# A transformer layer on eight cores: bank, order and buffer changes around seven places where one engine hands over to another

### What does this kernel compute?

```python
def layer_norm(x, g, b):            # g, b of the inputs; without them in the outer norms
    mu = mean(x); var = mean((x - mu) ** 2)
    return (x - mu) * rsqrt(var + 1e-5) * g + b

def linear_attn(q, k, v):           # 4 heads of 256
    q = softmax(q * 256 ** -0.25, axis=-1)       # over a head's columns
    k = softmax(k * 256 ** -0.25, axis=-2)       # over the 4096 tokens
    return einsum('bhnd,bhde->bhne', q, einsum('bhnd,bhne->bhde', k, v))

# x: (4, 4096, 1024) f32; D = 1024, FF = 4096, HIDDEN = 3072
def attn_block(x):
    h = layer_norm(x, ln1_g, ln1_b)
    x = x + linear_attn(h @ wq, h @ wk, h @ wv) @ wo + bo
    h = layer_norm(x, ln2_g, ln2_b)
    x = x + gelu_tanh(h @ w_ff1 + b_ff1) @ w_ff2 + b_ff2
    return x @ w_d + b_d

def ffn(x):                         # w_gate, w_up, w_down are int32 in -127..127, times 1/127
    return (silu(x @ wg.T) * (x @ wu.T)) @ wd.T

x = layernorm(x + attn_block(x))
x = layernorm(x + ffn(x))           # the output
```

### What does the change do?

Seven places are changed together. Three slots instead of two hold the rows that are added after W_d. The eight last FF2 tiles and the first eight W_d tiles use PSUM pairs one further in the rotation. The tiles of the last whole-width second products (FF2's fourth, the gated FFN's second) are computed one column half after the other, each with its own signal and its own addition. Half of the scaling of unit 4 (tiles 16 to 19 of the first norm) goes from VectorE to ScalarE. On ScalarE the scaling of the first four tiles of LN2 stands behind tiles 11 to 14, not 6, 8, 10 and 12. GpSimd asks for FF1's first weights after the attention's tile 6 and for FF2's first weights after its tile 15, without a wait for the transpose of row 14. At the end the statistics of tail tile 0 go to ScalarE, GpSimd norms row 14, and VectorE and ScalarE norm one half each of row 15. The diff is cut to these places; what is left out are the matching semaphore lists.

```diff
--- before.py
+++ after.py
@@ -106,7 +106,7 @@
     GB = [at("GB%d" % k, 4096, BF16, oG + 8 * KB * k) for k in range(2)]
     qn = at("qn", 2048, BF16, oXA)
     Sbc = at("Sbc", 1024, F32, oXA + 4 * KB)
-    xsD = at("xsD", 2048, F32, oXA)
+    xsD = [at("xsD%d" % k, 1024, F32, o) for k, o in enumerate((oXA, oXA + 4 * KB, oS2))]
     acc = at("acc", 1024, F32, oBI)
     BI = at("BI", 1024, F32, oBI)
     x2b = at("x2b", 3072, BF16, oS2 + 8 * KB)
@@ -255,7 +256,7 @@
     def fadds(f, n):
 
         if f[0] == "b":
-            return [f[1:3]] if f[3] == 1 else []
+            return [f[1:]]
         return [f + (0,), f + (1,)] if n == 1 else [f]
 
     def fdone(k, t):
@@ -276,8 +277,8 @@
     TAIL = list(range(7))
     tpair = [2, 5, 0, 2, 5, 0, 2]
     LASTB = (5, 6, 7, 4)
-    ASTAT = (1, 3, 5)
-    DSTAT = (0, 2, 4)
+    ASTAT = (0, 1, 3, 5)
+    DSTAT = (2, 4)
 
     STAT = {(4, 2): 0, (4, 3): 1, (5, 0): 2, (5, 1): 3, (5, 2): 4, (5, 3): 5, (6, 0): 6, (6, 1): 7}
@@ -327,9 +328,9 @@
     for t in range(4):
         spair[3, t] = 0
 
-    fpair = [(2 * t) % 3 for t in range(8)]
+    fpair = [(2 * t + 1) % 3 for t in range(8)]
     for t in range(16):
-        wpair[t] = (2 * t + 1) % 3 if t < 8 else t % 2
+        wpair[t] = (2 * t + 2) % 3 if t < 8 else t % 2
     pk = 15
     for n in range(2):
         for t in range(4):
@@ -702,21 +703,19 @@
                               start=start and c == 0, stop=stop and c == 3)
             return mm
 
-        def half_second(n, tile, part):
-
-            if part == 0:
-                take(0, 1)
+        def half_second(n, tile, hf):
+
+            take(hf)
             pe.wait_ge(*w_in("wn0" if n >= 16 else "f2_0"))
-            for hc in range(4 * part, 4 * part + 4):
+            for hc in range(8):
                 pe.wait_ge(*(v_g.at((n - 16, hc)) if n >= 16 else a_ge.at((n, hc))))
-                for hf in range(2):
-                    mm = e.matmul(bank(hf),
-                                  GB[n % 2][:, hc * 512 + tile * 128:hc * 512 + tile * 128 + 128],
-                                  S[0 if n >= 16 else 1][:, hc * 1024 + hf * 512:hc * 1024 + hf * 512 + 512],
-                                  start=(hc == 0), stop=(hc == 7))
-            if part == 1:
-                mm.then_inc(*p_s((n, tile)))
-                free[0] = free[1] = v_r.at((n, tile))
+                mm = e.matmul(bank(hf),
+                              GB[n % 2][:, hc * 512 + tile * 128:hc * 512 + tile * 128 + 128],
+                              S[0 if n >= 16 else 1][:, hc * 1024 + hf * 512:
+                                                     hc * 1024 + hf * 512 + 512],
+                              start=(hc == 0), stop=(hc == 7))
+            mm.then_inc(*p_s((n, tile, hf)))
+            free[hf] = v_r.at((n, tile, hf))
 
         def down(f):
             if f[0] == "b":
@@ -1117,14 +1116,13 @@
         def down(f):
 
             if f[0] == "b":
-                if f[3] == 1:
-                    second(f[1], f[2])
+                half_second(*f[1:])
                 return
             k, t = f[1], f[2]
             i, b = 8 * upair(k) + t, tpair[t] if k == LU else 0
             ve.wait_ge(*p_s.at(f))
             if k == 0:
-                ve.wait_ge(*v_r.at((16 + i // 4, i % 4)))
+                ve.wait_ge(*v_r.at((16, i) if i < 4 else (17, i % 4, 1)))
             elif k == 4:
                 ve.wait_ge(*g_xr.at(i))
             else:
@@ -1139,6 +1137,14 @@
                 e.scalar_tensor_tensor(rrow(i), bank(b, 2), S127 * S127, rrow(i), ALU.mult,
                                        ALU.add).then_inc(*v_r(f))
 
+        def half_second(n, tile, hf):
+
+            i = 4 * (n % 4) + tile
+            r = rrow(i)[:, hf * 512:hf * 512 + 512]
+            ve.wait_ge(*p_s.at((n, tile, hf)))
+            ve.wait_ge(*(g_b2.at(i) if n < 4 else g_xr.at(i)))
+            e.tensor_tensor(r, r, bank(hf), ALU.add).then_inc(*v_r((n, tile, hf)))
+
         def ff_add(f):
 
             k, t = f[1], f[2]
@@ -1147,14 +1153,17 @@
             if len(f) == 4:
                 cols = slice(f[3] * 512, f[3] * 512 + 512)
             ve.wait_ge(*p_s.at(f))
-            ve.wait_ge(*v_r.at((i // 4, i % 4) if k in (0, 6) else fdone(k - 1, t)))
+            if k in (0, 6):
+                ve.wait_ge(*v_r.at((i // 4, i % 4) if i < 12 else (3, i % 4, 1)))
+            else:
+                ve.wait_ge(*v_r.at(fdone(k - 1, t)))
             e.tensor_tensor(rrow(i)[:, cols], rrow(i)[:, cols], bank(b, 2)[:, cols],
                             ALU.add).then_inc(*v_r(f))
 
         def ff_adds(f, n):
             for x in fadds(f, n):
                 if f[0] == "b":
-                    second(*x)
+                    half_second(*x)
                 else:
                     ff_add(x)
@@ -1294,15 +1303,11 @@
             ve.wait_ge(*v_lb.at(3))
             o = 24 * (78 % 8)
             e.bn_aggr(ln[:, o + 12:o + 14], l4[:, 0:24]).then_inc(*v_ag(78))
-            r = rrow(14)[:, 0:512]
-            ve.wait_ge(*a_t.at("sh"))
-            e.tensor_scalar(r, r, l4[:, 28:29], l4[:, 29:30],
-                            ALU.mult, ALU.add).then_inc(*v_end(14))
+            neg_mean(78)
             ve.wait_ge(*a_rs.at(78))
-            for k in range(2):
-                r = r15[:, k * 512:(k + 1) * 512]
-                e.tensor_scalar(r, r, lcol(78, MU), lcol(78, RS),
-                                ALU.subtract, ALU.mult).then_inc(*v_end("y%d" % k))
+            r = r15[:, 0:512]
+            e.tensor_scalar(r, r, lcol(78, MU), lcol(78, RS),
+                            ALU.subtract, ALU.mult).then_inc(*v_end(0))
 
         stats_x(0)
         norm_x(0)
@@ -1330,7 +1335,7 @@
                 if i % 4 == 3:
                     scale_x(i // 4 + 1, 3)
             elif i >= 11 and i % 4 == 3:
-                for f in range(4):
+                for f in range(2 if i == 15 else 0, 4):
                     scale_x(i // 4 + 1, f)
             if i >= 11:
                 if i + 5 < 32:
@@ -1468,6 +1473,14 @@
                 e.activation(htc(j, c), htc(j, c), AF.Identity,
                              bias=pcol(B1, c), scale=pcol(G1, c)).then_inc(*a_ht((j, c)))
 
+        def scale_unit4(f):
+            for j in range(16, 20):
+                ac.wait_ge(*x_turn(j).at(j))
+            for c in (2 * f, 2 * f + 1):
+                r = HT[0][:, c * 512:c * 512 + 512]
+                op = e.activation(r, r, AF.Identity, bias=pcol(B1, c), scale=pcol(G1, c))
+            op.then_inc(*a_ht(("u4", f)))
+
         kq = [0]
 
         def exp_quarter(i, q):
@@ -1660,12 +1673,14 @@
                          bias=pcol(CEPS, 0)).then_inc(*a_ln(L))
             ac.wait_ge(*a_ln.at(L))
             e.activation(lcol(L, RS), lcol(L, TMP), AF.Exp, scale=-0.5).then_inc(*a_rs(L))
-            r = rrow(14)[:, 512:1024]
-            ac.wait_ge(*a_t.at("sh"))
-            e.activation(r, r, AF.Identity, bias=l4[:, 29:30],
-                         scale=l4[:, 28:29]).then_inc(*a_t("y"))
-            ac.wait_ge(*a_t.at("y"))
-            e.dma_start(y_d[14 * 128:15 * 128, 512:1024], r).then_inc(*d_y2(0))
+            shift(L)
+            r = rrow(15)[:, 512:1024]
+            ac.wait_ge(*v_lb.at(3))
+            ac.wait_ge(*a_sh.at(L))
+            e.activation(r, r, AF.Identity, bias=lcol(L, SH),
+                         scale=lcol(L, RS)).then_inc(*a_t("y1"))
+            ac.wait_ge(*a_t.at("y1"))
+            e.dma_start(y_d[15 * 128:16 * 128, 512:1024], r).then_inc(*d_y2(0))
 
         e.dma_start(pv[:, :], pv_d[:, 0:130]).then_inc(*d_pv(0))
         ac.wait_ge(*d_pv.at(0))
@@ -1685,6 +1700,9 @@
             if 8 <= i < 11:
                 rstd(2 * i - 5)
             exp_tile(i)
+            if i == 15:
+                for f in range(2):
+                    scale_unit4(f)
             if 9 <= i < 12:
                 g_first(i - 9)
             if 8 <= i < 11:
@@ -1704,9 +1722,9 @@
             cw(h)
         for i in range(16):
             attn_ln(i)
-            if i in (6, 8, 10, 12):
-                scale_h2(0, i - 6)
-                scale_h2(0, i - 5)
+            if 11 <= i < 15:
+                scale_h2(0, 2 * i - 22)
+                scale_h2(0, 2 * i - 21)
         for c in range(4):
             scale_h2(1, c)
         for hc in range(8):
@@ -1786,7 +1804,7 @@
             e.tensor_tensor(rrow(i), rrow(i), BI[:, :], ALU.add).then_inc(*g_b2(i))
 
         def add_bd(i):
-            gp.wait_ge(*d_xd[i % 2].at(i))
+            gp.wait_ge(*d_xd[i % 3].at(i))
             gp.wait_ge(*d_bd.at(0))
             e.tensor_tensor(xd(i), xd(i), BI[:, :], ALU.add).then_inc(*g_xd(i))
@@ -1863,11 +1881,11 @@
             add_bo(i)
         gp.wait_ge(*p_cw.at(7))
         gp.wait_ge(*d_row[15].at("xc"))
-        load(2, f1_d, 0, "f1_0")
         for i in range(10, 16):
             add_bo(i)
+        gp.wait_ge(*p_o.at(6))
+        load(2, f1_d, 0, "f1_0")
         gp.wait_ge(*p_o.at(15))
```

(74 more changed lines are left out.)

### What does the profiler show before the change?

How to read it: one execution, slowest core, us unless ns; L and a number is a source line. 1 busy time by engine, 2 the same in 40 slices (tenths; PEclk the granted TensorE clock), 3 DMA queues, 4 the chain that set the end, 5 groups by cost and what they waited for, 6 DMA issues and landing times.

```text
span 1349.5 us, 18665 instructions; the slowest of 8 cores (1337.6 to 1349.5 us)
## 1 busy us (share of the span) xinstructions
PE 1299.9 (96%) x6089; PEld 595.3 (44%) x6204; DVE 905.9 (67%) x1208; ACT 447.1 (33%) x792; POOL 684.3 (51%) x502
## 2 busy tenths in 40 slices
PE   5999999999999999999999998999999999999995
PEld 4444444445444444444444443444444444444442
DVE  5756775256833147877777767654678888987777
ACT  4722333122773212222222335431221222343223
POOL 0024441206466324545355416537587888877852
PEclk9999999999999999999999999999999999999998
DMA  9774543196775403633943559954022222233203
GB/s 202 180 147 98 101 96 65 31 198 212 137 98 91 71 0 48 109 64 63 163 88 63 100 135 187 216 145 155 0 94 94 94 94 94 94 120 107 86 32 125
DMA packets 141758, 145.00 MB, mean 107 GB/s; under 512 B 93280, under 2 KB 126304, under 8 KB 137696
## 3 DMA queue, kind: packets, MB, share of 16 engines
q1 hardware_dynamic: 125296, 97.34, 27.8%
q0 software_dynamic: 16080, 46.14, 19.7%
q10 hardware_dynamic: 288, 0.33, 0.1%
HBM read 152.70 MB, written 8.39 MB: 119 GB/s over the span
## 4 chain that ended last, share of the span: by engine, by line
PE 85%; DMA 6%; DVE 5%; issue 2%; ACT 1%; SPq 1%; POOL 0%; DVEq 0%; ACTq 0%; POOLq 0%
PE PS L701 28%; PE PS L739 11%; PE PS L731 9%; PE PS L531 6%; PE PS L560 5%; PE PS L658 4%; PE PS L691 4%; PE PS L629 4%; PE PS L545 3%; PE PS L673 2%; PE PS L713 2%; PE PS L573 2%; PE PS L644 2%; DMA S<-wff 2%; DMA xsA<-xkv 2%
## 5 line engine op out<-in xcount | busy, mean ns | idle before, releaser
L739 PE MATMUL PS<-F,GB 128*128 128x512 bf16 x751 | 179.8, 379 | 2.8 <-DVE R L1151 1.8
L1151 DVE TENSOR_TENSOR R<-R,PS 128x1024 f32<-128x1024 f32 (+1 forms) x118 | 118.3, 1017 | 58.1 <-PE PS L739 57.7
L731 PE MATMUL PS<-WN,GB 128*128 128x512 bf16 x565 | 135.2, 379 | 0.6
L1820 POOL TENSOR_TENSOR FX<-F 128x512 bf16<-128x512 bf16 x24 | 27.6, 1151 | 189.7 <-DMA F<-wff 102.1
L1775 POOL TENSOR_TENSOR acc<-acc,Ering 128x1024 f32<-128x1024 f32 x31 | 66.1, 2133 | 113.5 <-ACT Ering L1485 111.1
L739 PEld LDWEIGHTS PS<-F,GB 128*128 128x128 bf16 x768 | 71.6, 97 | 98.6 <-issue 23.8
L531 PE MATMUL PS<-S,HT 128*128 128x512 bf16 x448 | 103.0, 383 | 2.6 <-DVE HT L1030 2.6
L1603 ACT ACTIVATE qc<-PS 128x1024 f32<-128x1024 f32 x40 | 40.9, 1023 | 169.9 <-PE PS L701 169.8
L1139 DVE SCALAR_TENSOR_TENSOR R<-PS,R 128x1024 f32<-128x1024 f32 x75 | 91.5, 1221 | 5.2 <-PE PS L846 1.1
L1257 DVE TENSOR_TENSOR R<-R,PS 128x1024 f32<-128x1024 f32 x24 | 29.3, 1222 | 87.7 <-PE PS L658 83.8
L731 PEld LDWEIGHTS PS<-WN,GB 128*128 128x128 bf16 x576 | 54.7, 98 | 69.6 <-issue 10.1
(11 more groups left out here) (198 smaller groups left out, 2641.5 us busy)
## 6 DMA issues: line engine op xcount, KB each, us to landing
F<-wff POOLq DMA_DIRECT2D x24, 1024.0 KB, 13.5
WG<-wgT SPq DMA_DIRECT2D x10, 1024.0 KB, 7.8
WU<-wuT SPq DMA_DIRECT2D x10, 1024.0 KB, 10.1
WN<-wdT SPq DMA_DIRECT2D x10, 1024.0 KB, 5.2
xsA<-xkv SPq DMA_DIRECT2D x16, 512.0 KB, 6.3
xsB<-xkv SPq DMA_DIRECT2D x16, 512.0 KB, 4.3
R<-xkv SPq DMA_DIRECT2D x16, 512.0 KB, 10.3
xsD<-xkv SPq DMA_DIRECT2D x16, 512.0 KB, 4.3
```

Of the source, the lines that this page charges most:

```text
L731: mm = e.matmul(bank(hf), gtile(k, hc, t), WN[k % 2][:, hc * 1024 + hf * 512:hc * 1024 + hf * 512 + 512], start=(hc == 0), stop=(hc == 3))
L739: mm = e.matmul(bank(b), gtile(k, hc, t), F2[k % 2][:, hc * 1024 + hf * 512:hc * 1024 + hf * 512 + 512], start=(hc == 0), stop=(hc == 3))
L1151: e.tensor_tensor(rrow(i)[:, cols], rrow(i)[:, cols], bank(b, 2)[:, cols], ALU.add).then_inc(*v_r(f))
```

### What were the times without the change?

| | us |
|---|---|
| median of 3 runs (lowest, highest) | 1348.51 (1346.75, 1357.02) |
| profiled execution, its own time | 1351.04 |
| span of its slowest core (core 6); of all eight | 1349.5; 1337.6 to 1349.5 |
| TensorE busy | 1299.9 (96%) |
| VectorE / GpSimd / ScalarE busy | 905.9 (67%) / 684.3 (51%) / 447.1 (33%) |
| DMA, mean over the span | 107 GB/s |
| statistics of one tile on VectorE in the tail, two halves | 0.69 and 0.68 |
| last VectorE instruction ends / span ends | 1345.87 / 1349.5 |

### Did it help?

New time over old: 1.0046, so close to no change.

The change makes the kernel a little slower: 1359.32 us (median of ten runs, 1356.66 to 1508.19) against 1354.01 us for the kernel before beside it. The ratio is 1.0046, with a 95% interval of 1.0028 to 1.0065. The highest time is that of an execution in which the cores of one die ran at a lower clock; such executions stay in the medians and ranges and are left out of the ratios and of the counts of cores. The profiled execution took 1356.66 us and the span of its slowest core is 1355.1 us.

A forecast was written before the change was run, and what follows sets the result against it. TensorE, busy 96% of the span, was taken as the bound. Gains of 5.4 + 2.9 + 1.4 + 0.7 + 1.5 + 2.2 = 14.1 us on core 6, taken as 12 us, gave 1336.5 us, range 1329 to 1346.

The forecast's parts named there:

- FF2 starts 9 us earlier, so 2.6 + 1.75 us goes: At FF2's start: the earlier first load ends TensorE's 2.6 us wait and 1.75 us of slow matmuls after it.
- three residual slots: At the W_d additions: a load follows four tiles behind an addition, not three, so 5.4 us goes.
- half of unit 4's scaling on ScalarE: At unit 4 of the first norm: shared scaling still leaves about 1.5 of 4.4 us, a gain of 2.9 us.
- column halves: At the whole-tile additions of the last whole-width second products: TensorE's wait goes, a gain of 1.4 us.
- other banks for the last FF2 tiles: Around the last GELU, which ends at 795.8 us: only 0.7 of 1.8 us is gained.
- ScalarE's later LN2 scaling: At FF1's start: the last two scalings stand behind tile 14's normalisation, a new TensorE wait of 2.2 us.
- end, from the first tail matmul to the end of the span: At the kernel's end: one tile's statistics leave a VectorE that works without a pause, an estimated gain of 1.5 us.
- The forecast's own way to the other side: At FF1: weights asked for about 25 us later arrive behind the transposes, stall some 15 us; time about 1353 us.

### Why was the prediction wrong?

**Main cause.** The forecast was a gain of 12 us; the kernel became 0.46% slower. The change takes away a wait of GpSimd for the transpose of row 14 that stood ahead of FF2's weight load. It held back not only the load but also sixteen f32 bias adds that GpSimd runs right behind it, 37 us without a gap. Without the wait they start 1.4 to 2.5 us before VectorE's four bf16 scalings of the LN2 rows 4 to 7, not after them. On one core of the profiled execution a single scaling then took 34.5 us instead of 0.41, and TensorE, which needs these rows in FF1, stood still for 18.8 us. With one wait added that keeps the adds behind the scalings, and the load left early, the changed kernel took 1338.39 us instead of 1359.32; with only the wait for row 14 removed the kernel before went from 1350.43 to 1370.19 us, with seven of eight profiled cores over 1360 us.

**Why one core is enough.** After the change, 18 of 80 core spans (ten executions of eight cores) are over 1350 us, from 1353.7 us up, and the others have a median of 1335.9 us and are all under 1341; each execution has at least one of the 18, so a stall on fewer than one core in four set every time. That these 18 all had the same stall is inferred from their spans and clocks of 0.987 to 0.990; it is shown for the one that was profiled. Single spans of this kind came without this order too (1357.1 us at 0.990 on 1 of 104 core spans of the kernel before, 1355.6 us at 0.990 on 1 of 32 with the adds kept behind the scalings and ScalarE's old order), so a few of the 18 may have had another cause.

**The step that failed** is "FF2 starts 9 us earlier, so 2.6 + 1.75 us goes": asking for FF2's weights earlier was booked as the end of TensorE's 2.6 us wait for them and of the slow matmuls behind it, and as nothing else. The gain on the load was right: no core waits for FF2's weights after the change. But the step followed only the transfer and not the adds behind it in GpSimd's program, so the sum has no term for VectorE being held up; that term was 18.8 us of TensorE on the core that ended last. The trace before had both signs: with the adds behind them the scalings took 1.38 us, ending at 383.3 us, 1.5 us before the adds; and at 105 us, where GpSimd's accumulation was running, one VectorE scaling of the same shape took 2.34 us where the median there was 0.40 (core 6, ns, min/median/max):

```profile
L1030 DVE TENSOR_SCALAR HT<-HT,pv x8: 399/401/2341, 105.2 to 110.0; 128x512 bf16<-128x512 bf16 x8
```

**What shuts VectorE out.** On the stalled core ScalarE scaled the same tensor in the same stretch in 0.73 us apiece, and VectorE's f32 statistics ran beside the adds in their usual 0.69 us. Neither the data nor the adds as such are slow: in these rows the bf16 scaling in SBUF and GpSimd's add do not run together. The Trainium skill's page "SBUF — State Buffer", section "Who interferes with whom", states this rule: a `tensor_scalar` of VectorE in a two-port mode and a GpSimd instruction share one port pair, and the loser "fully blocks" for the whole instruction. The traces agree where a scaling took 2.35 to 2.44 us, about one add (37.15 us / 16 = 2.3 us). That the scaling ran in such a mode, and that the ports are the reason, no run here shows. The traces go further on the stalled core, where one scaling was passed over by about fifteen adds in a row (34.5 / 2.3). Why it is let in between two adds on one core and not on another stays open. After the change six cores start the scalings 2.39 to 2.50 us after the first add, while the second runs: the stalled one with 2.50 us, and two with the same 2.50 us that were let in. With only the wait for row 14 removed all seven cores with 2.45 to 2.46 us stalled. The three cores of the two traces that start 1.4 to 1.7 us after it, while the first add still runs, were let in; whether that is the reason was not tried.

A weaker case stands at the end of the changed kernel: on all eight cores VectorE's f32 normalisation of half a row (128x512) took 1.06 us beside GpSimd's normalisation of row 14, where one that no GpSimd instruction overlapped had taken 0.55 us before. It costs no time there, as ScalarE's half ends later.

**The rest of the sum held.** With the adds behind the scalings the time was 0.9916 of the kernel before (0.9888 to 0.9945), 11.3 us of 1350.43 us, where 12 us had been forecast. That it comes so near is in part luck: the median core gained only 7 us (1341.1 to 1334.15), and the rest is that the slowest core then lay about 3 us above the median one where it had lain about 8 above it, which the sum did not work out. Term by term, by TensorE's waits of all eight cores:

| part | before | after | forecast |
|---|---|---|---|
| three residual slots, wait for W_d's additions | 2.2 to 3.8 us | none | gone |
| half of unit 4's scaling on ScalarE | 1.0 to 3.5 us | at most 1.8 us | about a third left |
| column halves | 1.4 us | none; two new ones, 0.3 us together | gone |
| other banks for the last FF2 tiles | 1.8 us | 1.1 us, for the last GELU | 0.7 us gained |
| FF2's load | 2.6 and 1.0 us on two cores | none | gone |
| ScalarE's later LN2 scaling | none | 2.6 us on every core | 2.2 us |
| end, from the first tail matmul to the end of the span | 25.9 to 26.2 us | 25.4 to 25.6 us | 1.5 us gained |

The wait for ScalarE was forecast from the order of its program, and putting that order back gained 2.1 us (3.05 us in the median core). The one other term that was clearly mis-sized is the end: 0.3 to 0.7 us instead of 1.5. VectorE came to the last tile's quarters 1.0 us sooner (15.5 instead of 16.5 us after the first tail matmul on core 6), but ScalarE, which norms half of the last row after the scale and a further shift, ended only 0.75 us sooner than VectorE's last instruction had, and 4.1 us of store follow it where 3.6 us had followed VectorE. The forecast's own way to the other side, FF1's weights arriving late, is not what the trace of the change shows; it stands in one other trace, 9.5 us on one core with the row 14 wait put back (1348.6 us).

### What carries over to other kernels?

Before a wait is removed, list everything that stands behind it in that engine's program, and ask what each of those instructions will now run beside: a wait for one tensor can be the only thing that keeps two engines apart. Look for short bf16 VectorE instructions that a long run of GpSimd work would overlap, and put the run behind them by a wait of its own. On several cores judge by all spans: a stall that comes by chance on one core in five sets the time of nearly every execution, and the slowest core's profile alone hides that seven cores became faster.

### What did the runs show of the hardware that was not expected?

A VectorE instruction that takes 0.41 us alone took 34.5 us beside a gapless run of GpSimd adds of 2.3 us each. The outcome has two levels on cores that run the same program: about 2.4 us for each scaling (7.9 to 9.5 us for four) or almost the length of the run (36 us). How often the second came depended on the rest of the program: 18 of 80 core spans with the whole change, 23 of 32 with the one wait removed, both counted by spans over 1350 us.
